# Two first transfers trade queues in a recommendation kernel

**Trace summary.** How to read it: one execution, slowest core, us unless ns; L and a number is a source line. 1 busy time by engine, 2 the same in 40 slices (tenths; PEclk the granted TensorE clock), 3 DMA queues, 4 the chain that set the end, 5 groups by cost and what they waited for, 6 DMA issues and landing times.

```text
span 184.7 us, 4108 instructions
## 1 busy us (share of the span) xinstructions
PE 172.5 (93%) x1774; PEld 60.9 (33%) x1774; DVE 148.2 (80%) x147; ACT 53.3 (29%) x53; POOL 106.9 (58%) x114
## 2 busy tenths in 40 slices
PE   6778788989999999999799999999999999998994
PEld 6432332233332332322232233333323333331362
DVE  1899999999599898899969999798799986780500
ACT  3888496898100201112011111102110111101421
POOL 2687877878787777777778777777930022202000
PEclk9999999999999999999999999999999999999999
DMA  5996120441065970231010000000000000000000
GB/s 153 356 412 264 24 89 11 114 128 18 11 156 126 320 282 14 48 133 18 11 18 14 13 16 14 14 14 16 7 4 0 0 4 0 5 0 0 4 0 0
DMA packets 7786, 13.07 MB, mean 71 GB/s; under 512 B 2164, under 2 KB 4728, under 8 KB 7768
## 3 DMA queue, kind: packets, MB, share of 16 engines
q1 hardware_dynamic: 4552, 11.15, 17.8%
q0 software_dynamic: 3072, 1.58, 4.9%
q10 hardware_dynamic: 144, 0.08, 0.2%
HBM read 12.67 MB, written 0.00 MB: 69 GB/s over the span
## 4 chain that ended last, share of the span: by engine, by line
PE 48%; POOL 35%; issue 11%; DMA 4%; ACT 0%; DVE 0%
POOL emb L489 35%; PE ps_z L701 16%; PE ps_t L687 15%; PE ps_x L735 8%; PE ps_t L747 4%; DMA idx<-ids 3%; PE ps_t L721 2%; PE ps_t L681 1%; DMA emb<-tbl,idx 1%; PE ps_t L714 1%; PE ps_x L662 1%; PE ps_z L758 1%; ACT late_z L534 0%; DVE prod L617 0%
## 5 line engine op out<-in xcount | busy, mean ns | idle before, releaser
L603 DVE TENSOR_TENSOR prod<-ps_t,xt 128x1024 f32<-128x1024 f32 x100 | 116.7, 1218 | 16.6 <-PE ps_t L687 14.3
L489 POOL DMA_INDIRECT emb<-tbl,idx x96 | 95.8, 998 | 32.8 <-issue 29.0
L687 PE MATMUL ps_t<-xt,w_sb 32*128 32x512 f32 x360 | 54.3, 640 | 0.0
L701 PE MATMUL ps_z<-prod,ones 128*32 128x512 f32 x400 | 53.3, 605 | 0.0
L497 POOL TENSOR_TENSOR late_z<-late_z,tbl_oh 128x512 f32<-128x512 f32 x8 | 10.1, 1280 | 27.3 <-ACT tbl_oh L541 27.3
L687 PEld LDWEIGHTS ps_t<-xt,w_sb 32*128 32x128 f32 x360 | 16.6, 183 | 22.5 <-issue 14.2
L735 PE MATMUL ps_x<-late_z,late_w 128*32 128x256 f32 x320 | 22.2, 379 | 0.0
L563 DVE TENSOR_SCALAR hot_dve<-ids,ramp 128x2048 bf16<-128x2048 int16 x26 | 18.2, 748 | 3.7 <-DMA ids<-ids_oh 3.7
L701 PEld LDWEIGHTS ps_z<-prod,ones 128*32 128x32 f32 x400 | 7.9, 108 | 38.2 <-DVE prod L603 22.1
L512 ACT ACTIVATE hot_act<-ids,neg_ramp 128x2048 bf16<-128x2048 int16 x8 | 15.9, 1992 | 2.6 <-DMA ids<-ids_oh 2.6
L735 PEld LDWEIGHTS ps_x<-late_z,late_w 128*32 128x32 f32 x320 | 10.4, 110 | 18.4 <-issue 16.2
(11 more groups left out here) (65 smaller groups left out, 88.2 us busy)
## 6 DMA issues: line engine op xcount, KB each, us to landing
ids<-ids_oh SPq DMA_DIRECT2D x4, 512.0 KB, 6.9
emb<-tbl,idx POOLq DMA_INDIRECT x96, 2.3
late_w<-w SPq DMA_DIRECT2D x1, 1280.0 KB
tbl_oh<-small_tables SPq DMA_DIRECT2D x2, 512.0 KB, 7.1
w_sb<-w_pairs SPq DMA_DIRECT2D x1, 704.0 KB, 4.1
tbl_oh<-small_tables SPq DMA_DIRECT2D x1, 640.0 KB, 11.0
w_sb<-w_pairs SPq DMA_DIRECT2D x1, 640.0 KB
w_sb<-w_pairs SPq DMA_DIRECT2D x1, 576.0 KB, 4.6
```

Source lines behind the costliest of these rows:

```text
L489: nc.gpsimd.indirect_dma_start(emb[:, n % E_RING, t, u * D:(u + 1) * D], None, tables[field], bass.IndirectOffsetOnAxis(ap=idx[:, at:at + ...
L603: nc.vector.tensor_tensor(prod[:, g % PROD_RING, :].rearrange("p (i b) -> p i b", i=2), ps_t[PAIR[g]][:, :].rearrange("p (i b) -> p i b", ...
L687: last = nc.tensor.matmul(o, w_sb[s * D:(s + 1) * D, at:at + P], xt[s * D:(s + 1) * D, kk, :], start=True, stop=True)
L701: last = nc.tensor.matmul(ps_z[q * D:(q + 1) * D, :], ones[:, v * D:(v + 1) * D], prod[:, t // 2 % PROD_RING, t % 2 * B:(t % 2 + 1) * B], ...
```

**Starting point.**

| | before |
|---|---|
| device time, median of 3 runs | 186.9 us (186.24 to 186.99) |
| span of the profiled execution | 184.7 us |
| TensorE (PE) busy | 172.5 us, 93% |
| VectorE (DVE) busy | 148.2 us, 80% |
| GpSimd (POOL) busy | 106.9 us, 58% |
| ScalarE (ACT) busy | 53.3 us, 29% |
| chain that ended last, by engine | PE 48%, POOL 35%, issue 11%, DMA 4% |
| granted TensorE clock, mean | 1.000 |

**Reference program.**

```python
e = jnp.stack([tbl_0[ids[:, 0]], tbl_1[ids[:, 1]],
...
tbl_39[ids[:, 39]]], axis=1)
iidx, jidx = jnp.triu_indices(40, k=1)
z = jnp.einsum('bpd,pde,bpe->bp', e[:, iidx, :], bilinear_matrices, e[:, jidx, :])
h = jnp.concatenate([z, dense_ctx], axis=1)
h = jnp.maximum(h @ W_top1 + b_top1, 0.0)
h = jnp.maximum(h @ W_top2 + b_top2, 0.0)
y = h @ W_top3
```

**Patch.** The indices `idx` move from ACT's queue to the first place on SP's queue. The ids of block 0 move from the first place on SP's queue to ACT's queue, where they are the only transfer. Semaphores, tiles and all other transfers stay.

```diff
@@ -432,7 +432,7 @@
                 sp.dma_start(ids_oh[:, j, :, :].rearrange("p f b -> p (f b)"),
                              ids_oh_rows[j:j + 1, :].broadcast_to([P, FB * B])).then_inc(ids_oh_in[j], 16)
 
-            load_small_ids(0)
+            sp.dma_start(idx[:, :], ids).then_inc(ids_in, 16)
             load_small_tables(0)
             load_small_tables(1)
             load_small_ids(1)
@@ -513,7 +513,8 @@
                 act.wait_ge(distance_made, n + 1)
                 nc.scalar.activation(o, o, ACT.Relu, bias=1.0, scale=-1.0).then_inc(hot_made_act, 1)
 
-            act.dma_start(idx[:, :], ids).then_inc(ids_in, 16)
+            act.dma_start(ids_oh[:, 0, :, :].rearrange("p f b -> p (f b)"),
+                          ids_oh_rows[0:1, :].broadcast_to([P, FB * B])).then_inc(ids_oh_in[0], 16)
             act.wait_ge(ramp_made, len(OH_BLOCKS))
             nc.scalar.activation(neg_ramp[:, :], ramp[:, :], ACT.Copy, scale=-1.0).then_inc(neg_ramp_made, 1)
             act.wait_ge(neg_ramp_made, 1)
```

**Estimate beforehand.** Two transfers, indices and ids 0, bound the start; behind block 7's gather the chain is TensorE, with VectorE close. Landings about unchanged sum to 0 to -0.3 us, giving 186.5 us, range 185.4 to 187.4.

**Outcome.** The edit hardly moved the run time (-0.26%).

The changed kernel took 186.24 us (median of 22 runs, 185.79 to 187.53) where the kernel before took 187.0 us (22 runs, 186.24 to 188.3). The ratio is 0.9974, with a 95% interval of 0.9962 to 0.9986: faster, by about 0.49 us of 187.0 (0.3 to 0.7 us by the interval), which is less than half a per cent. The medians lie further apart, by 0.76 us: seven of the 22 runs of the changed kernel took 186.7 to 187.5 us, which counts in the ratio. Why they did is open: the three slowest had a mean granted clock of 1.000, and no trace of the seven is kept.

A forecast was written before the change was run, and what follows sets the result against it.

The forecast's parts named there:

- the lookups reach the end only at block 7: GpSimd's 96 back-to-back lookups: they delay the end once, at 92.05 us, where TensorE idles 1.08 us for block 7's gather.
- earlier indices are worth at most about 1.1 us: Start of the kernel: indices landing sooner can win back only TensorE's idle time at block 7, about 1.1 us.
- two queues are served packet for packet: First transfers: indices and ids 0 share evenly, 128 data packets each, so small ones gain nothing from the other queue.
- The count of bytes behind this: Start: about 624 kB moved until 4.3 us against 606 kB for indices and ids 0, so both land together.
- land where they did, within some 0.3 us: First transfers after the swap: indices and ids 0 keep their landing times, within some 0.3 us.
- The forecast sum of 0 to -0.3 us: Whole kernel: the swap's total effect if both landings stay, about 0 to -0.3 us.
- The way to a faster kernel: SP's queue served ahead: indices perhaps 2 us earlier, 1.08 us back at block 7, about 185.7 us; chance of faster 0.29.
- The way to a slower one: Ids 0 on ACT's queue yields to SP's tables, lands some 2 us later, near 187.8 us; chance of slower 0.12.

**Why the prediction was right, and where it missed.**

The main cause of the measured outcome: the change swapped which of the two transfers has its packets begin first. The indices landed earlier and the first lookup began 0.80 us sooner, which took away the 1.08 us that TensorE idled before block 7, a gathered block; but ids 0 landed later, the first one-hot began 0.67 us later, and TensorE's own line of work up to block 7 came 0.62 us later (91.59 against 92.05 - 1.08 = 90.97 us). What is left is 1.08 - 0.62 = 0.46 us, and the timed ratio of 0.9974 is 0.49 us. That the two agree so closely is in part luck, for two executions with the old order of transfers had landings 0.45 us apart.

The time itself, forecast as 186.5 us and no change that clears half a per cent, was 186.24 us: it lies in the range, and the measured gain is a quarter of a per cent, real but small.

Right: that the lookups reach the end only at block 7, and that earlier indices are worth at most about 1.1 us. With one lookup left out of the kernel before, so that every later gather came 1.25 us earlier, the time fell to 185.89 us, ratio 0.9941. With the same lookup left out of the changed kernel it stayed at 186.17 us, ratio 0.9975: there the lookups no longer counted.

Right in part: that two queues are served packet for packet. Between 2.1 and 3.1 us SP's queue moved 51 packets and ACT's 44 before the change, 59 and 43 after it. The count of bytes behind this (624 kB by 4.3 us, against 606 kB for the two transfers) does not show that both were done by then: the indices landed at 5.3 us (0.73 + 4.6).

The step that failed was what the prediction made of it, that indices and ids 0 "land where they did, within some 0.3 us". The issues lay within 0.01 us of each other, and the prediction took this for a common start. But SP's packets begin first, 21 to 1 by 2.1 us before the change and 38 to 5 after it, so the swap did matter: the first lookup began 0.80 us earlier and the first one-hot 0.67 us later. With SP's first issue held back by 0.42 us in the kernel before, ACT's queue had 98 packets to none, and the first lookup started at 2.90 us from ACT's queue. The forecast sum of 0 to -0.3 us was therefore too small, by 0.2 us at its far end, and it came that near by luck, because two misses, of 0.80 and 0.67 us, worked against each other.

Of the two other ways named, parts of both happened. The way to a faster kernel (SP's queue ahead, indices 2 us earlier, 185.7 us, though 1.08 us off 186.9 is 185.8) had the right sign for the indices; it left out that ids 0 would land later. The way to a slower one (ids 0 landing 2 us later) had the right sign for ids 0 and a third of the size. With both transfers on SP's queue, the indices first, the lookups began at 2.89 us and the one-hots at 6.33, and the gain was not measurable any more: 186.45 us, ratio 0.9989.

What stays open: why ids 0 lands later, and how much of it belongs to the change. The old order of transfers had one-hots at 5.30 and at 5.75 us in two executions, the changed order 5.83 to 6.16 us in three. Turns with the indices don't account for it: in two kernels the indices had landed by 2.7 us (with both transfers on SP's queue, and with SP's first issue held back), and ids 0 still landed 5.0 us after its issue, against 4.5 and 4.9 us in the old order and 5.0 to 5.3 us in the changed one. The stretch from 2.1 to 2.5 us in which the changed kernel starts 12 packets and the kernel before 31 may be part of it; nothing shows what causes it. Nor does a run show why SP's packets begin first when both transfers are issued together.

**What to carry to other kernels.**

When two lines of work start from two transfers and meet later, work out for each the time from its first instruction to the meeting; the end follows the later sum, and a change that speeds one transfer at the other's cost gains only until the two sums cross. Here they cross when the first one-hot starts 0.79 us after the first lookup (86.41 - 85.62): before the change it started 0.34 us ahead, after it 1.13 us behind. Equal issue times on two queues don't mean an equal start: count each queue's packets in the first microseconds before saying who shares with whom. Such a count says who began, not when the last packet lands: with ids 0 cut to half in the changed kernel, the indices led by 50 packets to 6 in place of 38 to 5, and landed after 4.3 us in place of 3.8.

**What the runs showed of the hardware.**

A transfer of 80 KB landed 1.9 us after its issue when its packets went first and alone, and 3.7 to 5.1 us after when a 512 KB transfer on the other queue took turns with it. The 512 KB transfer itself took about 5 us to land either way: 4.5 to 5.3 us beside the small one, 5.0 us in two kernels in which the small one had landed by 2.7 us. A lead of a few tenths of a microsecond at issue decided which of the two went first: holding SP's first transfer back by 0.42 us took the first lookup from 5.64 to 2.90 us. From the first one-hot to block 7, 85.6 us and on TensorE's line, six executions of five different kernels agreed within 0.02 us (85.60 to 85.62).
